# The state-space stage of a hybrid block, rebuilt in four parts of 512 tokens

### Which function is being tuned?

```python
def _L0_attn_a_ref(u, ...):                      # u: layer-normed x, 8 x 256 x 128
    Win_n, Wout_n = W_in / max(sigma(W_in), 1), W_out / max(sigma(W_out), 1)   # sigma: largest singular value
    u_scaled = exp(log_gamma) * einsum('btd,nd->btn', u, Win_n)
    delta_raw, b_raw, c_raw = split(einsum('btd,kd->btk', u, Wp) + bp, 3)
    delta = softplus(delta_raw + delta_bias)
    alpha = softplus(alpha_log)
    a = minimum(exp(-delta * alpha), 1.0 - EPS_A)
    b, c = tanh(b_raw), tanh(c_raw)
    p = a * a + c * c
    r = b * b
    q = a * b
    disc = (p - r) * (p - r) + 4.0 * q * q
    lam_max = 0.5 * (p + r + sqrt(disc + EPS))
    scale = maximum(sqrt(lam_max + EPS), 1.0)
    a, b, c = a / scale, b / scale, c / scale
    z_bt = scan(z -> a * z + b * u_scaled), shifted by one token
    return einsum('btn,on->bto', c * z_bt, Wout_n)

x = x + _L0_attn_a_ref(layernorm(x), ...)
x = x + ffn(layernorm(x))         # 8 experts, top 2, and a shared one
x = x + attention(layernorm(x))   # 16 heads, mixed before and after softmax
x = x + ffn(layernorm(x))
```

### What does the change do?

The state-space stage is written anew, for four parts of 512 tokens that follow each other through the engines. With `a` unbounded still, the new form takes `(c-b)^2 + a^2` and `(c+b)^2 + a^2`: their product is the discriminant, and their sum is twice `p + r`, so the largest eigenvalue is a quarter of the sum plus twice the root. Roots are an exponential of half a logarithm, so Scalar uses one table set up to the squares and another from the logarithms on. Vector adds the terms, and GpSimd's large passes of this stage go to Vector, which also takes the low halves of the expert weights; their high halves, most steps of the power iteration and its norms (sums of squares in place of the trace of a square) go to Scalar. `x` is loaded in four pieces, and three loads move to Scalar's queue. The last part's scan and the last two `mixed` come after the feed-forward has begun. Cut to its core (removed lines are mostly left out; they stand in the listing above):

```diff
+SCALAR_ROUNDS = (0, 1, 4, 5)
...
+            for c in range(CHUNKS):
+                sp.dma_start(X[:, c * CHUNK:(c + 1) * CHUNK].rearrange("p (t n) -> p t n", n=P),
+                             x.rearrange("(t p) n -> p t n", p=P)[:, c * CT:(c + 1) * CT, :]).then_inc(in_x[c], 16)
...
-            for n, (lo, full, hi) in enumerate(((WGL, WG, WGH), (WUL, WU, WUH), (WDL, WD, WDH))):
-                pool.wait_ge(w_hi, n + 2)
-                nc.gpsimd.tensor_tensor(lo[:, :], full[:, :], hi[:, :].bitcast(F32), ALU.subtract).then_inc(w_lo, 1)
...
+            def weights_low(n):
+                hi, lo, full = ((WGH, WGL, WG), (WUH, WUL, WU), (WDH, WDL, WD))[n]
+                dve.wait_ge(w_hi, n + 1)
+                nc.vector.tensor_tensor(lo[:, :], full[:, :], hi[:, :].bitcast(F32), ALU.subtract).then_inc(w_lo, 1)
...
+            def differences(c):
+                dve.wait_ge(SA["tb"], c + 1)
+                dve.wait_ge(SA["tc"], c + 1)
+                nc.vector.tensor_tensor(part(4, c), part(3, c), part(2, c), ALU.subtract).then_inc(SA["c-b"], 1)
...
+            def bound_squares(c):
+                dve.wait_ge(SA["a2"], c + 1)
+                dve.wait_ge(SA["c-b2"], c + 1)
+                nc.vector.scalar_tensor_tensor(part(4, c), part(9, c), (1.0 - EPS_A) ** 2, part(4, c), ALU.min,
+                                               ALU.add).then_inc(SA["d-"], 1)
+                dve.wait_ge(SA["c+b2"], c + 1)
+                nc.vector.scalar_tensor_tensor(part(5, c), part(9, c), (1.0 - EPS_A) ** 2, part(5, c), ALU.min,
+                                               ALU.add).then_inc(SA["d+"], 1)
...
+            def discriminant(c):
+                dve.wait_ge(SA["d-"], c + 1)
+                dve.wait_ge(SA["d+"], c + 1)
+                nc.vector.tensor_tensor(part(9, c), part(4, c), part(5, c), ALU.mult).then_inc(SA["disc"], 1)
+            def sum_of_both(c):
+                dve.wait_ge(SA["disc"], c + 1)
+                nc.vector.tensor_tensor(part(4, c), part(4, c), part(5, c), ALU.add).then_inc(SA["both"], 1)
+            def largest(c):
+                dve.wait_ge(SA["root"], c + 1)
+                dve.wait_ge(SA["both"], c + 1)
+                nc.vector.scalar_tensor_tensor(part(9, c), part(9, c), 2.0, part(4, c), ALU.mult,
+                                               ALU.add).then_inc(SA["sum"], 1)
...
+            def decay(c):
+                dve.wait_ge(SA["a"], c + 1)
+                dve.wait_ge(SA["inv"], c + 1)
+                nc.vector.scalar_tensor_tensor(part(0, c), part(0, c), 1.0 - EPS_A, part(4, c), ALU.min,
+                                               ALU.mult).then_inc(SA["an"], 1)
+                dve.wait_ge(SA["bu"], c + 1)
+                nc.vector.tensor_tensor(part(1, c), part(1, c), part(4, c), ALU.mult).then_inc(SA["bn"], 1)
+                dve.wait_ge(SA["an"], c + 1)
+                nc.vector.memset(by_batch(part(0, c))[:, :, 0:1], 0.0)
+                link(nc.vector.memset(by_batch(part(2, c))[:, :, 0:1], 0.0))
...
+            normalised(0)
+            measured(2)
+            measured(3)
+            low_turned(0)
+            normalised(1)
+            scale_step(1)
+            normalised(2)
+            low_turned(1)
+            normalised(3)
+            above_zero(0)
+            low_turned(2)
+            above_zero(1)
+            differences(0)
+            weights_low(0)
+            low_turned(3)
+            scale_step(2)
+            differences(1)
+            keep_step(2, 1)
...
+            weights_low(2)
+            keep_step(3, 2)
+            differences(3)
+            softplus(0)
...
+            input_gated(0)
             softplus(1)
+            scale_step(4)
+            softplus(2)
+            bound_squares(0)
             discriminant(0)
+            sum_of_both(0)
+            softplus(3)
+            bound_squares(1)
             discriminant(1)
+            sum_of_both(1)
+            input_gated(1)
             scale_step(5)
+            bound_squares(2)
+            discriminant(2)
+            largest(0)
+            sum_of_both(2)
+            input_gated(2)
+            bound_squares(3)
+            discriminant(3)
+            largest(1)
+            sum_of_both(3)
+            input_gated(3)
+            decay(0)
             scan(0)
+            largest(2)
+            output_gate(0)
             output(0)
+            largest(3)
+            decay(1)
+            dve.wait_ge(square_kept, ROUNDS * SQUARINGS)
             nc.vector.tensor_tensor(DIAG[:, :, :], POW[:, :, :], ID2, ALU.mult)
             link(nc.vector.tensor_tensor(GRAM[:, :, :], POW[:, :, :], GRAM[:, :, :], ALU.mult))
             nc.vector.tensor_reduce(tr2[:, 0:2], DIAG[:, :, :], AX.X, ALU.add)
             nc.vector.tensor_reduce(tr2[:, 2:4], GRAM[:, :, :], AX.X, ALU.add).then_inc(trace_part, 1)
             scan(1)
+            output_gate(1)
             dve.wait_ge(trace_ready, ROUNDS + 1)
+            link(nc.vector.tensor_scalar(sig[:, 4:6], TRACE[:, 0:2], TINY, None, ALU.max))
+            link(nc.vector.reciprocal(sig[:, 2:4], sig[:, 4:6]))
+            link(nc.vector.tensor_tensor(sig[:, 4:6], TRACE[:, 2:4], sig[:, 2:4], ALU.mult))
+            nc.vector.tensor_scalar(sig[:, 0:2], sig[:, 4:6], 1.0, None, ALU.max).then_inc(sigma_lam, 1)
             output(1)
+            decay(2)
             dve.wait_ge(sigma_root, 1)
             link(nc.vector.tensor_tensor(sig[:, 4:5], sig[:, 2:3], sig[:, 3:4], ALU.mult))
+            link(nc.vector.tensor_tensor(sig[:, 7:8], sig[:, 4:5], lg[:, 1:2], ALU.mult))
             mixed(0)
+            dve.wait_ge(SA["res"], 1)
+            tile_statistics(0, CT)
+            means(0, CT)
+            scan(2)
+            output_gate(2)
+            output(2)
+            decay(3)
+            mixed(1)
...
+            def last_parts(n):
+                if n == 1:
+                    scan(3)
+                    output_gate(3)
+                    output(3)
+                if n == 2:
+                    mixed(2)
+                    mixed(3)
+            feed_forward(0, last_parts, start_of_attention)
...
+            nc.scalar.preload_act_table_set("exp_and_others")
...
+            def norms(i):
+                of = GRAM if i == 0 else POW
+                for m in range(2):
+                    ins = nc.scalar.activation(DIAG[:, m, :], of[:, m, :], ACT.Square, accum_out=tr2[:, m:m + 1])
+                ins.then_inc(trace_part, 1)
+            def scale_step(i):
+                act.wait_ge(scale_ready, SCALAR_ROUNDS.index(i) + 1)
+                act.wait_ge(square_ready, i * SQUARINGS + 2)
+                for m in range(2):
+                    ins = nc.scalar.mul(POW[:, m, :], SQUARE[:, m, :], sig[:, 2 + m:3 + m])
+                ins.then_inc(square_kept, 1)
+                act.wait_ge(square_kept, i * SQUARINGS + 1)
...
+            def keep_step(i, n):
+                act.wait_ge(square_ready, i * SQUARINGS + n + 2)
+                nc.scalar.copy(POW[:, :, :], SQUARE).then_inc(square_kept, 1)
+                act.wait_ge(square_kept, i * SQUARINGS + n + 1)
...
+            def weights_high(n):
+                hi, full = ((WGH, WG), (WUH, WU), (WDH, WD))[n]
+                act.wait_ge(in_w[n], 16)
+                nc.scalar.copy(hi[:, :], full[:, :]).then_inc(w_hi, 1)
...
+            def decay_squared(c):
+                act.wait_ge(SA["sp"], c + 1)
+                nc.scalar.activation(part(9, c), part(0, c), ACT.Exp, scale=ssc[:, 7:8]).then_inc(SA["a2"], 1)
+            def decay(c):
+                nc.scalar.activation(part(0, c), part(0, c), ACT.Exp, scale=ssc[:, 1:2]).then_inc(SA["a"], 1)
+            def log_discriminant(c):
+                act.wait_ge(SA["disc"], c + 1)
+                nc.scalar.activation(part(9, c), part(9, c), ACT.Ln, bias=eps[:, 0:1]).then_inc(SA["log"], 1)
+            def root_discriminant(c):
+                act.wait_ge(SA["log"], c + 1)
+                nc.scalar.activation(part(9, c), part(9, c), ACT.Exp, scale=0.5).then_inc(SA["root"], 1)
+            def log_largest(c):
+                act.wait_ge(SA["sum"], c + 1)
+                nc.scalar.activation(part(9, c), part(9, c), ACT.Ln, bias=eps[:, 0:1],
+                                     scale=0.25).then_inc(SA["llam"], 1)
+            def above_one(c):
+                act.wait_ge(SA["llam"], c + 1)
+                nc.scalar.activation(part(9, c), part(9, c), ACT.Relu).then_inc(SA["relu"], 1)
+            def inverse(c):
+                act.wait_ge(SA["relu"], c + 1)
+                nc.scalar.activation(part(4, c), part(9, c), ACT.Exp, scale=-0.5).then_inc(SA["inv"], 1)
...
+            exponential(0)
+            tanh_c(0)
+            keep_step(1, 1)
+            high_turned(2)
+            absolute(1)
+            tanh_b(1)
+            exponential(1)
+            keep_step(1, 2)
+            norms(2)
+            tanh_c(1)
+            high_turned(3)
+            weights_high(0)
```

(303 more changed lines are left out.)

308 lines of the change are left out of this document (111 added, 197 removed).

### Where does the old version spend its time?

The page is one execution under the profiler, slowest core; times in us unless marked ns, Lnnn a source line. Parts: engine busy times, 40 slices in busy tenths (PEclk is TensorE's granted clock), DMA queues, the critical chain, the costliest instruction groups (busy, mean ns, idle before and its releaser), DMA issues.

```text
span 656.9 us, 11786 instructions
## 1 busy us (share of the span) xinstructions
PE 579.1 (88%) x3194; PEld 498.9 (76%) x3194; DVE 528.3 (80%) x1221; ACT 449.6 (68%) x1096; POOL 384.6 (59%) x451
## 2 busy tenths in 40 slices
PE   3653446899999989899999999999999989999996
PEld 2442335688888767899999999999999767888884
DVE  4879987876768878899999999999888687686764
ACT  2273531576675444899999999999999657666653
POOL 1455381578747657766555565655555238775664
PEclk9985556999999999999999999999999989999999
DMA  8000000000000000000000000000000000000001
GB/s 263 15 0 0 1 0 11 23 0 2 1 0 1 0 1 0 2 0 0 0 0 0 0 0 0 0 0 0 1 0 2 0 1 1 0 1 16 17 1 32
DMA packets 6783, 6.49 MB, mean 10 GB/s; under 512 B 1248, under 2 KB 5600, under 8 KB 6752
## 3 DMA queue, kind: packets, MB, share of 16 engines
q1 hardware_dynamic: 6752, 6.12, 3.0%
HBM read 5.07 MB, written 1.05 MB: 9 GB/s over the span
## 4 chain that ended last, share of the span: by engine, by line
PE 75%; DVE 15%; POOL 3%; issue 3%; ACT 3%; DMA 1%; POOLq 0%; SPq 0%; DVEq 0%; ACTq 0%
PE PS L1308 16%; PE PS L185 15%; PE PS L186 15%; PE PS L187 15%; PE PS L1328 8%; DVE FW L470 2%; DVE DIAG L488 1%; POOL rs L311 1%; DVE stats L458 1%; PE PS L1162 1%; DMA X<-x 1%; POOL HL L378 1%; DVE WDH L535 1%; DVE FW L577 1%; DVE F L594 1%
## 5 line engine op out<-in xcount | busy, mean ns | idle before, releaser
L378 POOL TENSOR_TENSOR HL<-F,HH 128x512 fp32r<-128x512 f32 x104 | 134.4, 1295 | 63.7 <-ACT HH L987 63.3
L434 POOL TENSOR_TENSOR F<-F,rz 128x256 f32<-128x256 f32 x128 | 78.7, 615 | 101.8 <-DVE rz L856 101.2
L1308 PE MATMUL PS<-F,FW 128*128 (+1 forms) x512 | 131.3, 380 | 0.1
L1058 ACT ACTIVATE F<-PS,nmax 128x256 f32<-128x256 f32 x256 | 120.5, 483 | 3.0 <-DVE nmax L865 3.0
L860 DVE TENSOR_TENSOR HL<-PS,HH 128x512 fp32r<-128x512 f32 x128 | 88.4, 691 | 22.8 <-ACT HH L1053 20.8
L981 ACT ACTIVATE F<-PS 128x512 f32<-128x512 f32 x104 | 62.1, 598 | 53.2 <-PE PS L187 51.8
L737 DVE TENSOR_TENSOR F<-F,PS 128x512 f32<-128x512 f32 x88 | 60.1, 683 | 46.0 <-ACT F L981 33.4
L185 PE MATMUL PS<-HH,VH 128*128 128x256 f32 x256 | 95.8, 374 | 0.2 <-DVE HL L860 0.2
L1308 PEld LDWEIGHTS PS<-F,FW 128*128 128x128 f32 x512 | 87.6, 190 | 7.2 <-issue 0.4
L865 DVE TENSOR_REDUCE nmax<-PS 128x2 f32<-128x512 f32 x128 | 87.1, 681 | 0.1
L1053 ACT CAST HH<-PS 128x512 fp32r<-128x512 f32 x128 | 75.3, 588 | 11.3 <-PE PS L1328 1.2
(11 more groups left out here) (187 smaller groups left out, 1249.1 us busy)
## 6 DMA issues: line engine op xcount, KB each, us to landing
out<-X SPq DMA_DIRECT2D x4, 256.0 KB, 2.3
FW<-w_gate SPq DMA_DIRECT2D x1, 832.0 KB, 5.3
FW<-w_up SPq DMA_DIRECT2D x1, 832.0 KB, 7.0
FW<-w_down SPq DMA_DIRECT2D x1, 832.0 KB, 9.1
FW<-rope SPq DMA_DIRECT2D x1, 512.0 KB, 3.6
WQ<-w_qkv SPq DMA_DIRECT2D x1, 320.0 KB, 5.9
WS<-w_ssm SPq DMA_DIRECT2D x1, 256.0 KB, 6.0
WN<-w_in_out SPq DMA_DIRECT2D x1, 128.0 KB, 2.2
```

Source lines behind the costliest of these rows:

```text
L378: nc.gpsimd.tensor_tensor(HL[n % 5][:, :], HF[n % 4][:, :], HH[n % 5][:, :].bitcast(F32), ALU.subtract).then_inc(G["lo"], 1)
L434: nc.gpsimd.tensor_tensor(PN[k][:, T:2 * T], PN[k][:, T:2 * T], rz[k][:, 1:2].broadcast_to([P, T]), ALU.mult).then_inc(SH["pn"], 1)
L1058: last = nc.scalar.activation(PN[k][:, i * T:(i + 1) * T], score_bank(k)[:, i * T:(i + 1) * T], ACT.Exp, bias=nmax[k][:, i:i + 1], accum_o ...
L1308: last = nc.tensor.matmul(score_bank(k)[:, i * T:(i + 1) * T], QP[k][:, i * P:(i + 1) * P], KF[:, bass.ts(x // HEADS, T)], start=True, sto ...
```

### How long did it take before?

| what | value |
|---|---|
| time, median of 3 runs | 660.88 us (660.45 to 662.35) |
| profiled execution: time, span | 658.71 us, 656.9 us |
| PE busy over the span | 579.1 us (88%) |
| DVE busy | 528.3 us (80%) |
| ACT busy | 449.6 us (68%) |
| POOL busy | 384.6 us (59%) |

### Did it help?

The edit saved 4.2% of the run time.

The kernel after takes 633.45 us (median of 4 runs, 632.1 to 634.44) where the kernel before takes 660.76 (median of 4): ratio 0.9581, 95% interval 0.9554 to 0.9607, so it is 27.3 us faster. The profiled execution's span went from 656.9 to 630.1 us.

A forecast was written before the change was run, and what follows sets the result against it. The prediction took Vector to pace the stage up to the first gate matmul: 4 (start) + 69 (work) + 17 (waiting) put the gate near 91 to 95 us, some 21 us earlier, so 640 us, 8 in 10 between 630 and 650.

The forecast's parts named there:

- Vector paces the stage: State-space stage up to the first gate matmul: Vector sets the pace, busy 92 us in all; TensorE and Scalar mostly wait.
- The list makes 69 us: Vector's work before the gate: 54 us in four parts, plus expert weights' low halves, power iteration's share and final traces.
- full speed: Vector's passes in the stage, without large GpSimd passes beside them: a 1,024-wide one took 2.63 us beside one of 1.21.
- The work starts earlier, at 4 us in place of 8.9: Stage start: Vector waits for all of x until 8.88 us; a quarter of it should be there at about 4.
- I allow 17 us of waiting for Vector: Vector's waiting before the gate, in a ping-pong with Scalar: 17 us where there were 12 after the load.
- The forecast of 21 us: First gate matmul near 91 to 95 us, some 21 us earlier than the 114.85 of before.
- A microsecond won before the gate reaches the end nearly whole: Feed-forward and attention after 130 us are unchanged, so time won before the first gate should nearly all reach the end.
- The strongest way to a slower end: Stage's chains and eighteen squarings wait between Vector's and Scalar's in-order queues: waiting some 45 us, time 668 us; slower 0.04.

### Why was the prediction right, and where its sum was not?

The prediction was 640 us with a range of 630 to 650; measured were 633.45. The direction, the place and the main mechanism were right; two terms of its sum were not. The stage ends with the feed-forward's first gate matmul, below called the gate.

**The main cause is that Vector no longer shares its stage with GpSimd.** In the kernel before, GpSimd ran thirteen large elementwise passes in this stage (ten of 1,024 columns and three of 1,664), busy for 42 us in all, and a Vector pass with two SBUF operands that met one waited until it ended. Shown from both sides: cutting GpSimd's large passes to one column in the kernel before, with Vector's list kept, brought 20.9 us (639.83 us) where the whole change brought 27.3, and took Vector's busy time before the gate from 92.06 to 70.4 us, and in the trace of before no engine waits for one of those passes (the only waits for GpSimd in the stage, 2.5 us, are for the normalisation's roots); adding ten GpSimd passes, which nobody waits for, to the kernel after cost 15.1 us (648.51 us) and took it from 69.1 to 86.66. The two agree in size: 0.50 us of time for each us of GpSimd's passes one way (20.9 of 42), 0.53 the other (15.1 of 28.6, or 0.48 without the 1.5 us that the gate was late before the first added pass). The Trainium skill states this in "SBUF — State Buffer", section "Who interferes with whom": Vector and GpSimd share one pair of ports as an exclusive lock, and a Vector instruction with two SBUF inputs contends with a GpSimd instruction that reads SBUF. The trace agrees: a scan issued 0.2 us after a GpSimd pass took 4.27 us where it took 2.29 alone, and products with one operand in PSUM were not held (1.22 us).

**"Vector paces the stage": right from 43 us on.** From there to the gate Vector is busy for 39.48 of 42.94 us, and when GpSimd's added passes, from 34 us on, made it busy for 17.6 us more, the gate came 18.6 us later. Up to 43 us the chain that ended last lies on TensorE and Scalar, and Vector has 3.5 of its 38.0 us.

**"The list makes 69 us": right in the sum (69.1 measured), wrong in the reason.** The prediction named two causes, a shorter list and full speed. The old list at full speed is already 70.4 us. What GpSimd's work, the low halves among it, added to Vector, the steps of the power iteration given to Scalar and the cheaper algebra took away: the list did not shrink to speak of, it was let run. That relief was needed. By an estimate from the traces the thirteen passes take about 17.8 us on Vector itself (ten of 1.21 us, three of 1.88 to 1.89), nearly the 21.7 us of Vector's time that they cost it on GpSimd (92.06 less 70.4); moving them alone would have won little. No run moved them alone.

**"The work starts earlier, at 4 us in place of 8.9": the start is earlier (4.65 us), but it is worth nothing.** With the old loads put back Vector started at 8.72 us and the kernel took 632.56 us, the same. The first 43 us are tied to TensorE and Scalar, to the power iteration and Scalar's other work, and the old order of loads gives that iteration its weights 2.2 us earlier (first product at 3.23 and not 5.41 us). The failed step is taking a start of Vector for a start of the chain: with the late start Vector waited 9.7 us afterwards (87.40 less 8.72 less 68.95), with the early one 12.6. That the 4 us of the sum came near the 4.65 measured is therefore luck as far as the time goes. What `x` in pieces is worth with the weights loaded first was not tried.

**"I allow 17 us of waiting for Vector": mis-sized.** After the start of its first pass at 4.65 us Vector waited 12.6 us (86.35 less 4.65 less 69.1). The prediction came to the 17 from 12 us "after the load" in the kernel before; but these 12 are its wait from 36.92 us on, and from the load's landing at 8.88 us it was 15.5, so the waiting shrank where it was expected to grow. The forecast of 21 us put the gate at 93.9 us, and it came at 86.35. Of these 7.5 us, 4.4 are the waiting, and 3.9 are in the prediction's own sum, as 4, 69 and 17 make 90; the later start takes 0.65 back. Of the 7.5 us, 6.5 show in the time.

**"A microsecond won before the gate reaches the end nearly whole": right.** The gate came 28.5 us earlier and the span fell by 26.8.

**The strongest way to a slower end, a ping-pong of the in-order queues with 45 us of waiting, did not happen.** Scalar had 54.6 us of work before the gate (52 were estimated) and Vector waited 12.6 us after its first pass.

**What stays open:** the last 6.4 us, between the kernel before without GpSimd's large passes (639.83) and the kernel after (633.45). With the old loads on both sides, the former leaves Vector idle for 23.7 us before the gate and the latter for 18.45, and the old list is 1.4 us longer. Whether the four parts, Scalar's share of the power iteration or the new place of the last part's scan closed these gaps was not taken apart; that scan still ran before the gate matmul (80.12 us).

### What carries over to other kernels?

Before moving elementwise work to GpSimd because it idles, look at Vector's passes beside it: if one line takes 1.2 us alone and 2.6 in company, GpSimd's passes are paid for on Vector. Here every us of GpSimd's two-operand passes cost the kernel about half a us. Giving the work to Vector itself would by the estimate above have cost Vector nearly as much, so it paid because Vector was relieved at the same time, through Scalar and a cheaper form. And an earlier start of the pacing engine is only worth something if the first chain that it joins starts earlier too.

### What did the runs show of the hardware that was not expected?

- The turn-taking does not depend on the size of Vector's pass: one on a single column per partition took 2.29 us beside a 1,024-wide GpSimd pass.
- GpSimd pays as well: its 1,024-wide pass takes 2.34 us alone, and took 4.33 us behind a Vector scan; the ten added passes averaged 2.86.
- It is not only passes with two operands: in the kernel before, a rounding copy of 1,664 columns, which has one operand, took 4.56 us (at 28.10 us) while GpSimd worked, and 1.02 with GpSimd's passes cut.
